# A vision tower on one core: tokens times 1 + D at step 0, decays further on, fill matmuls, and one normalising instruction per tile

## The diff under test

Four things change. First, TensorE multiplies the octet's tokens by 1 + D behind the product with C at step 0, not ahead of the first sum at step 1. Second, ScalarE's decays 5, 6 and 7 move from steps 0, 2 and 3 to steps 2, 3 and 3. Third, TensorE gets matmuls whose result nobody reads (bank 7): three in each of steps 5 to 7 of the last octet, and seven behind it. Fourth, the transposed tiles in PSUM stand 256 columns apart and hold the upper 64 channels twice, so that one ScalarE instruction normalises a tile where two did. Besides, GpSimd sets comb_rows to one behind its roots of the first layer norm, where VectorE did it between the statistics and the second parts, and VectorE splits the gate's weights during the start-up.

```diff
-            sp.wait_ge(s_ones, 1)
+            sp.wait_ge(s_ones, 3)
...
+            def tokens_through(o, par):
+                pe.wait_ge(s_res, CREDIT + o * 2)
+                nc.tensor.matmul(bank(4, 128, W), diag_d[:, 0, :], xt[:, par, 0, :], start=True, stop=False)
+                nc.tensor.matmul(bank(5, 64, W), diag_d[:, 1, 0:D1], xt[:, par, 1, :], start=True, stop=False)
+
             def add_states(o, par, m):
 
-                if m == 0:
-                    pe.wait_ge(s_res, CREDIT + o * 2)
-                    nc.tensor.matmul(bank(4, 128, W), diag_d[:, 0, :], xt[:, par, 0, :], start=True, stop=False)
-                    nc.tensor.matmul(bank(5, 64, W), diag_d[:, 1, 0:D1], xt[:, par, 1, :], start=True,
-                                     stop=False)
...
-                    cols, off = slice((b * MT + k) * 128, (b * MT + k + 1) * 128), k * D
+                    cols, off = slice((b * MT + k) * 128, (b * MT + k + 1) * 128), k * MW
                     nc.tensor.transpose(psum[:, b % EARLY, off:off + D0], res_low[:, cols], id_sb[:, :])
-                    mm = nc.tensor.transpose(psum[:, b % EARLY, off + D0:off + D], res_high[0:D1, cols],
-                                             id_sb[0:D1, 0:D1])
+                    for at in (off + D0, off + D):
+                        mm = nc.tensor.transpose(psum[:, b % EARLY, at:at + D1], res_high[0:D1, cols],
+                                                 id_sb[0:D1, 0:D1])
...
                     if m == 0:
                         c_product(o, par)
+                        tokens_through(o, par)
...
                     if not next_states and m >= STEPS - EARLY:
                         to_tokens(m - (STEPS - EARLY))
+                        warm_end(3)
...
+            def warm_end(n):
+                for _ in range(n):
+                    nc.tensor.matmul(bank(7, 128, 256), ones_sb[:, :], w_delta[:, 0, :], start=True, stop=True)
...
             octet(OCTS - 2, 0, OCTS // 2 - 1, True, False)
+            pe.wait_ge(s_bcact, OCTS)
             octet(OCTS - 1, 1, OCTS // 2 - 1, False, False)
+            warm_end(7)
...
-            DECAYS_AT = {0: (5,), 1: (), 2: (6,), 3: (7,), 4: (), 5: (8,), 6: (9, 10), 7: (11, 12)}
+            DECAYS_AT = {0: (), 1: (), 2: (5,), 3: (6, 7), 4: (), 5: (8,), 6: (9, 10), 7: (11, 12)}
...
                     own = dict(scale=rstd[:, b, k:k + 1], bias=nmr[:, b, k:k + 1])
-                    fn(hn[:, b % EARLY, k, 0:D0], psum[:, b % EARLY, k * D:k * D + D0], ACT.Identity, None, **own)
-                    i = fn(hn[:, b % EARLY, k, D0:].rearrange("p (c n) -> p c n", c=2),
-                           psum[:, b % EARLY, k * D + D0:(k + 1) * D].unsqueeze(1).to_broadcast([128, 2, D1]),
-                           ACT.Identity, None, **own)
+                    i = fn(hn[:, b % EARLY, k, :], psum[:, b % EARLY, k * MW:(k + 1) * MW], ACT.Identity, None, **own)
...
+            act.wait_ge(s_ones, 1)
             act.wait_ge(s_bias_in, 16 * (CH + 2 * GRP))
...
+            nc.gpsimd.memset(comb_rows[:, :], 1.0).then_inc(s_ones, 1)
             pool.wait_ge(s_gl, PAIRS)
...
+            dve.wait_ge(s_w2, 16 * N_W2)
+            for k in range(2):
+                V.tensor_copy(gate_r[:, 2 * k, :], gate_w_sb[:, k, :]).then_inc(s_gate, 1)
+            dve.wait_ge(s_gate, 2)
+            for k in range(2):
+                V.tensor_tensor(gate_r[:, 2 * k + 1, :], gate_w_sb[:, k, :], gate_r[:, 2 * k, :].bitcast(F32),
+                                ALU.subtract).then_inc(s_gate, 1)
...
-                    V.bn_stats(st6[:, b, k, :], psum[:, b % EARLY, k * D:(k + 1) * D]).then_inc(s_ln, 1)
+                    V.bn_stats(st6[:, b, k, :], psum[:, b % EARLY, k * MW:k * MW + D]).then_inc(s_ln, 1)
...
             V.tensor_copy(pair_r[:, :], pair_sb[:, :])
-            V.memset(comb_rows[:, :], 1.0).then_inc(s_ones, 1)
```

## What the kernel has to compute

```python
h = tok(x)                                  # 64 x 36 x 192
# attn(h): A_bar, B_bar from a softplus, a root mean square and a tanh clamp of delta
A_bar = (1.0 + half) / denom
Bx = B_bar * x_in[..., None]
_, all_h = lax.associative_scan(op, (A_bar, Bx), axis=1)
y = jnp.sum(C_sel[:, :, None, :] * all_h, axis=-1)
attn = y + D_param * x
h = _layernorm(h + attn)                    # so the tokens enter times 1 + D
h = _layernorm(h + ffn(h))                  # gate, eight experts and a shared one
```

## Baseline

| | |
|---|---|
| median of 3 executions | 577.39 us (575.06 to 578.67) |
| profiled execution, its own time | 577.92 us |
| its span in the profile | 576.1 us |
| busy: TensorE, VectorE, ScalarE, GpSimd | 484.1, 469.5, 295.8, 219.8 us |
| VectorE busy, 195 to 230 us (one octet) | 33.19 us of 35 |
| last ch summed by TensorE | 331.3 us |
| first hidden product of the experts | 362.87 us |
| one decay of a step, three instructions of ScalarE | 1.39 us |

### Profiler output for the unedited kernel

How to read it: one execution, slowest core, us unless ns; L and a number is a source line. 1 busy time by engine, 2 the same in 40 slices (tenths; PEclk the granted TensorE clock), 3 DMA queues, 4 the chain that set the end, 5 groups by cost and what they waited for, 6 DMA issues and landing times.

```text
span 576.1 us, 7800 instructions
## 1 busy us (share of the span) xinstructions
PE 484.1 (84%) x2569; PEld 337.3 (59%) x2569; DVE 469.5 (81%) x763; ACT 295.8 (51%) x576; POOL 219.8 (38%) x187
## 2 busy tenths in 40 slices
PE   8678879778798787976485679978999999999994
PEld 6444334334343333433121256877999999999993
DVE  1648999999999999999999974699867677867773
ACT  1556677476774767748772076433243233333230
POOL 0414434544345443454495931104322222323222
PEclk9896999979999899999757555999999999999999
DMA  8136191661916619066193010007021120403000
GB/s 289 65 94 174 43 263 29 159 172 37 268 26 152 180 33 235 0 164 188 49 220 84 0 48 0 2 3 166 7 71 32 34 70 8 99 7 97 9 7 27
DMA packets 26943, 52.05 MB, mean 90 GB/s; under 512 B 7057, under 2 KB 16784, under 8 KB 26914
## 3 DMA queue, kind: packets, MB, share of 16 engines
q1 hardware_dynamic: 25986, 51.36, 34.9%
q10 hardware_dynamic: 928, 0.33, 0.2%
HBM read 47.93 MB, written 3.67 MB: 90 GB/s over the span
## 4 chain that ended last, share of the span: by engine, by line
PE 39%; DMA 15%; DVE 15%; ACT 13%; issue 9%; SPq 7%; POOL 1%; DVEq 0%; ACTq 0%; POOLq 0%
PE psum L664 21%; DMA abar<-lnd_rows 11%; PE psum L701 7%; SPq L320 4%; DVE h L1100 3%; DVE ch L1112 3%; DMA lnd_rows<-lnd 3%; SPq L327 3%; DVE v L1080 2%; ACT zr L728 2%; ACT abar L728 2%; ACT ze L728 2%; ACT L785 2%; PE psum L539 2%; PE psum L549 1%
## 5 line engine op out<-in xcount | busy, mean ns | idle before, releaser
L921 POOL TENSOR_TENSOR vsum<-v 128x888 f32<-128x888 f32 x63 | 108.1, 1715 | 152.5 <-DVE h L1100 142.2
L1100 DVE TENSOR_TENSOR_SCAN h<-abar,vsum 128x888 f32<-128x888 f32 x64 | 137.0, 2141 | 6.2
L728 ACT ACTIVATE abar<-abar,decay_bias 128x288 f32<-128x288 f32 x186 | 86.0, 526 | 61.6 <-DMA abar<-lnd_rows 61.4
L728 ACT ACTIVATE h<-psum,bias_sb 128x384 f32<-128x384 f32 (+1 forms) x84 | 48.8, 581 | 113.5 <-PE psum L664 113.5
L472 PE MATMUL psum<-u,spread 32*128 32x288 f32 x384 | 53.2, 491 | 42.5 <-DVE v L1080 21.8
L1298 DVE SCALAR_TENSOR_TENSOR prod<-psum,bias_sb,h 128x384 f32<-128x384 f32 (+1 forms) x84 | 51.5, 613 | 38.8 <-ACT h L728 38.5
L1080 DVE TENSOR_TENSOR v<-psum,b_rows 128x864 f32<-128x864 f32 x64 | 66.3, 1036 | 4.0 <-PE psum L472 3.9
L1112 DVE TENSOR_TENSOR ch<-h,psum 128x864 f32<-128x864 f32 x64 | 66.8, 1044 | 1.5 <-PE psum L489 0.8
L472 PEld LDWEIGHTS psum<-u,spread 32*128 32x128 f32 x384 | 21.2, 198 | 75.4 <-DVE v L1080 42.9
L664 PE MATMUL psum<-h_hi,w_hi 128*128 128x384 f32 (+1 forms) x168 | 59.2, 353 | 1.1 <-DVE prod L1298 1.1
L435 PE MATMUL psum<-patch_sb,w_tok_sb 128*128 128x296 f32 x192 | 60.1, 438 | 0.0
(11 more groups left out here) (199 smaller groups left out, 828.0 us busy)
## 6 DMA issues: line engine op xcount, KB each, us to landing
abar<-lnd_rows SPq DMA_DIRECT2D x62, 444.0 KB, 8.7
patch_sb<-in_patches_dram SPq DMA_DIRECT2D x7, 888.0 KB, 11.5
res_low<-comb_rows_out SPq DMA_DIRECT2D x3, 864.0 KB, 6.2
res_high<-comb_rows_out SPq DMA_DIRECT2D x3, 864.0 KB, 6.2
lnd_rows<-lnd SPq DMA_DIRECT2D x48, 37.0 KB
out_dram<-ot SPq DMA_DIRECT2D x18, 96.0 KB, 1.6
raw_low<-in_w_low_dram SPq DMA_DIRECT2D x2, 576.0 KB, 7.1
raw_tail<-in_w_tail_dram SPq DMA_DIRECT2D x2, 576.0 KB, 8.4
```

What stands on the lines that cost most here:

```text
L728: i = nc.scalar.activation(out, in_, f, **kw)
L921: nc.gpsimd.tensor_tensor(vsum[:, m % 2], v[:, m % 2, 0:3 * W], v[:, m % 2, 1:3 * W + 1], ALU.add).then_inc(s_vs, 1)
L1100: V.tensor_tensor_scan(f3(h[:, :, :]), f3(abar[:, m % AB]), vsum[:, m % 2], 0.0, ALU.mult, ALU.add).then_inc(s_h, 1)
```

## On the chip

Change in run time: -1.4%.

The changed kernel took 571.35 us (median, 568.04 to 576.76) where the kernel before took 578.03 us in the same comparison: ratio 0.9864, 95% interval 0.9826 to 0.9901, so 1.4% faster. The profiled execution took 571.39 us, with a span of 569.6 us. A ratio leaves out executions more than 1.5% above the kernel's fastest one; a median counts them all.

The account below looks back on a forecast made before the run. It took VectorE to bound the scan and TensorE's half clock to slow the layer norm, with the experts left alone. Sum: 577.4 - 3 (scan) - 7 (layer norm) = 567.4, say 567.5 us; range 561.0 to 576.0.

Parts of the forecast that it names:

- 3 us from the scan: Scan stage: less VectorE idle time before dl, partly offset by a new wait; net 0.4 to 0.6 us in seven octets.
- 7 us from the layer norm: Layer norm: fill matmuls bring back TensorE's full clock, shortening six rounds; about 7 us less.
- six rounds of 3.72 us down to 2.6 us: Layer norm: at full clock, TensorE's work about 2.4 us a round, ScalarE's about 0.8, with handovers 2.6 us.
- ScalarE's two instructions: Layer norm: normalising one pair of tiles takes about 0.8 us, where four instructions took 1.46 us.
- 1.02 us in every octet: Scan, step 1: VectorE's idle time before dl, behind ScalarE's decay and logarithm; most of it should go.
- The term given back: Scan: token products wait for res_high ahead of u's spread, so v starts later; about 0.4 us as a new wait.
- The other side that was named: Last octet and layer norm: fill does not raise the clock, delays states and adds work; about 584 us; slower given 0.08.

## Review

### Why the prediction was right, and where it missed

The prediction was 567.5 us, a range of 561 to 576 us, and faster by over 1% with a chance of 0.72. The kernel took 571.35 us, ratio 0.9864 (0.9826 to 0.9901): 1.4% faster, inside the range and the way forecast. It summed 3 us from the scan and 7 us from the layer norm. Between the two profiled executions the layer norm gave 8.1 us, the scan nothing, and the experts took 1.8 us back.

**The main cause is TensorE's clock in the layer norm, and the fill gives it.** Before, the clock was at half (1.2 GHz) from 318 us to about 358 us, and the stretch from the last sum of the scan to the first hidden product of the experts took 32.8 us. With the change the clock was full (2.4 GHz) from 324 us and the stretch took 24.6 us. Without the fill matmuls, all else kept, it took 32.7 us and the kernel 1.0039 of the time before (1.0008 to 1.0070). With the fill matmuls alone on the old kernel it took 28.0 us, and the kernel 0.9928 (0.9895 to 0.9960). The Trainium skill says the same, under "What's actually happening" of "TensorE: Matmul & The Clock Gate": "the default state is throttled, and activity releases the throttle." By that rule the trace agrees for the fill. It bears less on the layer norm's own work: transposes and narrow gate products kept TensorE busy for over 20 us at half clock, and the clock came back only at about 358 us, on the last of them. Which of the fill matmuls are needed was not tried: in the changed kernel the clock was full again when only the first three of sixteen had run.

**Layer norm, 7 us forecast, 8.1 us measured: the mechanism was right, and a part of the gain was not foreseen.** The forecast took six rounds of 3.72 us down to 2.6 us. The six rounds from the third pair of tiles to the ninth went from 3.53 to 2.42 us each in the mean, which is 6.6 us. The other 1.5 us came ahead of these rounds and behind them, which the forecast had at nothing; 1.2 us of it is that ScalarE normalised the first two pairs in 2.14 us and not 2.90, and the last in 1.02 and not 1.47. ScalarE's two instructions were put at 0.8 us and took 1.02 us. The Trainium skill, "ScalarE: Activation LUTs", under "What ACT_TABLE_LOAD costs", gives a cost per instruction beside its elements, and more for each per-partition scale or bias, so that fewer and longer instructions are cheaper. An estimate worked out from that page's figures is 1.08 us for the pair of 256 columns, and the trace has 1.02; for the four of 128 columns that they replace it is 1.64 us, and the trace has 1.46, so the saving was 0.44 us and not the 0.56 of the estimate.

**The parts do not add.** One normalising instruction per tile, the doubled transposes, the memset on GpSimd and the gate's early split brought 0.1 us together at half clock (32.8 to 32.7 us) and 3.4 us at full clock (28.0 to 24.6 us). Outside the six rounds they brought 1.4 to 1.5 us at either clock. In the rounds they cost 1.3 us at half clock, for TensorE set the pace there and its extra transposes made a round 0.22 us longer (3.94 us against 3.72); at full clock, where ScalarE was idle for only 0.74 us of two rounds (5.17 us), the rounds gained 1.9 us. The prediction counted them inside its one 2.6 us round and did not say that they hang on the clock. No run took one of the parts alone, so how these 1.9 us split among them is open.

**Scan, 3 us forecast, nothing measured in the first profile: this is the step that failed.** The prediction took 1.02 us in every octet off VectorE's wait before the sum dl, and gave 0.4 us back before v, since TensorE's token products now stand ahead of the spread that v waits for. Both terms were off. The wait before dl did vanish, but 1.02 us was the wait of one octet; over six octets it was 4.5 us, 0.75 us each. The wait before v grew from 0.1 to 5.5 us, and the scan took 253.9 us as before. The term given back was worked out at full clock, where v in fact waited 0 to 0.41 us. TensorE stands idle for res_high ahead of the token products (2.78 us in one octet), and in some octets the clock falls behind that idle time, so that the spread, and in some also the token products, run at half clock: the spread took 1.34 us in place of 0.76, and v waited up to 2.23 us. The changed scan code took 253.9, 252.8 and 251.0 us in three profiled executions (the last without the fill, and much faster than that kernel's median), where the old one took 253.9 and 253.8, so its gain is 0 to 2.9 us. Both moves were undone singly. With the decays back where they were, the scan took 256.0 us and v waited 7.9 us; but this is one execution, in which the spread ran at half clock in all six octets and not in four, so it does not show what the decays are worth. With the tokens back at step 1, the kernel took 0.9865 of the time before where the changed kernel on the same chip took 0.9882. The intervals overlap, though the medians of all executions, 570.56 and 574.23 us, lean to the tokens at step 1; it stays open.

**Behind the layer norm 1.8 us were lost, which the prediction did not have.** The experts took 215.0 us where they took 213.2. TensorE waits 2.11 us for a bank near the end; in the profiled execution the clock fell just behind that wait and twelve output products took 3.88 us. In another execution of the same kernel the same wait of 2.11 us left the clock full, the products took 2.20 us, and the experts 212.0 us; in the kernel before, too, it left the clock full. So this loss belongs to the execution as far as these profiles show, and not to the change. The Trainium skill, in the same section of "TensorE: Matmul & The Clock Gate", calls "run-variable" how many matmuls one kernel runs before its clock is raised; these two executions show as much for a fall of the clock.

**The other side that was named, 584 us if the fill did not raise the clock, did not come as a whole, but its mechanism showed.** With the decays back, the clock fell at about 322.6 us and stayed at half until 332.4 us, two groups of three fill matmuls ran at half clock (2.93 us each, 1.56 at full), and the last sum came 2.2 us late. In the second profile of the changed kernel it came 0.7 us late (25.9 us behind the last cu and not 25.2).

### What to carry to other kernels

Where a stage shows TensorE busy all through and the granted clock at half, look at the idle gap ahead of it: dummy matmuls around that gap bought 4.7 us here, and made 3.4 us of other savings count that had been worth 0.1 us. Fill has its price when it runs at half clock on the path of real work, 2.2 us here, so it belongs where TensorE has slack even at half clock. When work is moved on TensorE so that it stands behind a wait, price what follows at half clock too: 0.4 us of expected wait became up to 2.23 us. And take a wait from the sum over all rounds, not from one: 1.02 us in one octet was 0.75 us in the mean.

### What the runs showed of the hardware that was not expected

TensorE was busy in every window from 336 us to 356 us of the kernel before, with transposes and gate products eight columns wide, and the granted clock stayed at 0.50. It rose at about 358 us, still some 5 us ahead of the first hidden product (362.87 us), while TensorE ran the last transposes and gate products:

```profile
358.00:360.00 2.00, 1.76 (x13) 0.92 0.00 0
```

In the changed kernel a stretch of the same work, entered at full clock, kept 1.00 to the end of the layer norm. So the same work ran at either clock, depending on how it was entered. Nor did fill raise the clock at once each time: with the decays back TensorE was busy without a gap for about 10 us, two groups of fill among it, before the clock rose at 332.4 us, where in the changed kernel it rose about 5 us after TensorE went on at 318.26 us.

The same idle time of 2.11 us lowered the clock in one execution of the changed kernel and not in another (3.88 us against 2.20 us for the same twelve products). Executions of the changed kernel in one comparison ran from 568.09 to 578.77 us, with mean granted clocks from 0.939 to 0.908.
